# Moving four small exponentials from ScalarE to GpSimd in an attention and mixture kernel

## What was changed

The four exponentials leave ScalarE. GpSimd takes each as a power with a constant tile of e as base, read by broadcast over the eight experts. They stand at the same places of the list, now in GpSimd's queue.

```diff
+import math
...
+        euler = sb("euler", [P, TH])
...
             nc.gpsimd.memset(half_exp[:], -0.5).then_inc(sem("pool_step"), 1)
-            pool.wait_ge(sem("pool_step"), 3)
+            nc.gpsimd.memset(euler[:], math.e).then_inc(sem("pool_step"), 1)
+            pool.wait_ge(sem("pool_step"), 4)
...
+                elif step in ("exp_gate", "exp_router"):
+                    kind = step[4:]
+                    pool.wait_ge(sem(f"{kind}_shifted"), n[0] + 1)
+                    w = weights[:, half_tiles(n[0])]
+                    nc.gpsimd.tensor_tensor(w, euler[:].unsqueeze(2).broadcast_to([P, TH, E]), w,
+                                            ALU.pow).then_inc(sem(f"{kind}_exp"), 1)
...
-                elif step == "exp_gate":
-                    act.wait_ge(sem("gate_shifted"), n[0] + 1)
-                    w = weights[:, half_tiles(n[0])]
-                    nc.scalar.activation(w, w, ACT.Exp).then_inc(sem("gate_exp"), 1)
...
-                elif step == "exp_router":
-                    act.wait_ge(sem("router_shifted"), n[0] + 1)
-                    w = weights[:, half_tiles(n[0])]
-                    nc.scalar.activation(w, w, ACT.Exp).then_inc(sem("router_exp"), 1)
```

More of the change, by code:

```diff
@@ L433, in _ @@
                                         pattern=[[-DK0, HP]], channel_multiplier=1).then_inc(sem("pool_step"), 1)
-                pool.wait_ge(sem("pool_step"), 4 + 2 * a2)
+                pool.wait_ge(sem("pool_step"), 5 + 2 * a2)
                 nc.gpsimd.affine_select(out=own, in_=own, compare_op=ALU.is_ge, fill=0.0, base=DK0 - 1,
                                         pattern=[[DK0, HP]], channel_multiplier=-1).then_inc(sem("pool_step"), 1)
-                pool.wait_ge(sem("pool_step"), 5 + 2 * a2)
+                pool.wait_ge(sem("pool_step"), 6 + 2 * a2)
             def by_head(ap):
```

## What the kernel has to compute

```python
def _L0_ffn_ref(x, gate_w, gate_b, expert_w, expert_b):
    pooled = x.mean(axis=1)
    logits = pooled @ gate_w.T + gate_b
    topk_vals, _ = jax.lax.top_k(logits, K)
    masked = jnp.where(logits < topk_vals[:, -1:], -jnp.inf, logits)
    gates = jax.nn.softmax(masked, axis=-1)
    expert_out = jax.nn.gelu(jnp.einsum('bsd,eod->beso', x, expert_w) + expert_b[None, :, None, :], approximate=False)
    return jnp.einsum('be,beso->bso', gates, expert_out)
...
def _L1_ffn_ref(x, W1, b1, W2, b2, ln_gamma, ln_beta, Wr, br):
    h = (x - mu) * jax.lax.rsqrt(var + 1e-05) * ln_gamma + ln_beta
    logits = jnp.einsum('bsh,he->bse', h, Wr) + br
    probs = jax.nn.softmax(logits, axis=-1)
    ...
    pre = jnp.einsum('bsh,ehf->besf', x, W1s) + b1s[None, :, None, :]
    act = jax.nn.gelu(pre)
    y = jnp.einsum('besf,efh->besh', act, W2s) + b2s[None, :, None, :]
    return jnp.einsum('bse,besh->bsh', probs, y)
```

## Where the time went without the edit

| | |
|---|---|
| measured, median of three | 287.2 us |
| the profiled execution's own time | 286.99 us |
| its span | 285.2 us |
| busy PE / VectorE / ScalarE / GpSimd | 84% / 65% / 65% / 32% of the span |
| mean granted TensorE clock | 0.936 |
| table loads on ScalarE | 14 of 1.283 us, 2 of them ahead of the router's exponential |
| gate exponential (ScalarE, x2) | 0.22 us each, starts at 98.3 and 157.2 |
| router exponential (ScalarE, x2) | 0.23 us each, starts at 240.2 and 273.4 |
| VectorE's shift ahead of each | starts at 97.0, 156.9, 239.3, 272.4, 0.19 us |
| VectorE's first use of each | starts at 100.2, 158.8, 240.5, 273.7 |
| last three lines on VectorE | the last sum of shares at 281.35, 1.14 us |

### Profiler output for the unedited kernel

One profiled execution on the slowest core, in us unless ns is written; L12 is line 12 of the kernel. 1 busy time (PEld: TensorE's weight loads), 2 busy tenths in 40 slices (PEclk: granted clock), 3 DMA queues, 4 the chain that ended last, 5 costly groups with the idle time before them and its releaser, 6 DMA issues. The chain is left out here.

```text
span 285.2 us, 4087 instructions
## 1 busy us (share of the span) xinstructions
PE 240.9 (84%) x1456; PEld 144.1 (51%) x1456; DVE 184.8 (65%) x498; ACT 185.1 (65%) x204; POOL 91.8 (32%) x66
## 2 busy tenths in 40 slices
PE   0899999889998999976739999579339999999893
PEld 0554597544757753463214437136322444859483
DVE  3746589678798338787984697955139386824333
ACT  1378677468977858458567899877743358970470
POOL 2257570243422021711152555333102034551100
PEclk9999989999997899999977999969956999999998
DMA  7998200000000000000000000000000000000101
GB/s 175 298 264 167 67 2 0 0 2 0 2 3 0 0 2 0 0 0 3 0 0 0 1 0 2 0 0 5 0 2 0 0 0 2 0 0 2 38 2 37
DMA packets 12906, 7.70 MB, mean 27 GB/s; under 512 B 3003, under 2 KB 12246, under 8 KB 12758
## 3 DMA queue, kind: packets, MB, share of 16 engines
q1 hardware_dynamic: 12886, 7.44, 10.4%
HBM read 6.91 MB, written 0.52 MB: 26 GB/s over the span
## 5 line engine op out<-in xcount | busy, mean ns | idle before, releaser
L575 ACT ACTIVATE below<-ranked_w,trial 128x2048 bf16<-128x2048 f32 (+1 forms) x31 | 61.9, 1997 | 13.6 <-DVE trial L751 13.4
L465 POOL TENSOR_TENSOR work<-work,row_max 128x1024 f32<-128x1024 f32 x16 | 30.6, 1909 | 22.8 <-DVE row_max L701 22.8
L1229 PE MATMUL big<-vo_w,ctx_T 128*64 128x512 f32 x128 | 34.7, 694 | 0.0
L447 POOL TENSOR_TENSOR rstd<-var_eps,half_exp 128x4 f32<-128x4 f32 x12 | 12.1, 1009 | 66.9 <-DVE var_eps L654 66.9
L1193 PE MATMUL big<-ctx_T,qk_w 128*128 128x512 f32 x64 | 33.0, 639 | 0.0
L484 ACT ACTIVATE wide<-big 128x1024 f32<-128x1024 f32 x16 | 16.1, 1022 | 18.6 <-PE big L1229 13.9
L477 POOL TENSOR_TENSOR work<-work,row_inv 128x1024 f32<-128x1024 f32 x8 | 15.3, 1908 | 34.7 <-DVE row_inv L973 34.7
L1051 PE MATMUL small<-signs,groups 128*128 128x1 f32 x62 | 10.8, 244 | 16.8 <-ACT below L575 16.8
L484 ACT ACTIVATE keys<-big 128x1024 f32<-128x1024 f32 x17 | 17.3, 1019 | 10.3 <-PE big L1193 8.2
L1051 PEld LDWEIGHTS small<-signs,groups 128*128 128x128 f32 x62 | 10.4, 206 | 26.7 <-issue 19.8
L472 POOL TENSOR_TENSOR work<-work,gates 128x1024 f32<-128x1024 f32 x8 | 15.5, 1943 | 23.2 <-ACT work L484 23.2
(11 more groups left out here) (193 smaller groups left out, 456.1 us busy)
## 6 DMA issues: line engine op xcount, KB each, us to landing
ranked_w<-in_L_ffn_W_dram SPq DMA_DIRECT2D x4, 256.0 KB, 6.9
ctx_tok<-in_ctx_dram SPq DMA_DIRECT2D x1, 512.0 KB, 4.2
xt<-in_x_dram SPq DMA_DIRECT2D x1, 512.0 KB, 5.0
raw<-in_L_xattn_Wo_dram SPq DMA_DIRECT2D x1, 512.0 KB, 4.2
raw<-in_L_xattn_Wq_dram SPq DMA_DIRECT2D x1, 512.0 KB, 5.1
raw<-in_L_xattn_Wk_dram SPq DMA_DIRECT2D x1, 512.0 KB, 6.5
w<-in_L_xattn_W_dram SPq DMA_DIRECT2D x2, 256.0 KB, 7.6
expert_w<-in_L_ffn_expert_w_dram SPq DMA_DIRECT2D x1, 512.0 KB, 8.6
```

Of the source, the lines that this page charges most:

```text
L465: nc.gpsimd.tensor_tensor(buf, buf, by_head(row_max[:, t]), ALU.subtract).then_inc(sem(f"shifted{step[-1]}"), 1)
L575: nc.scalar.activation(below[:], searched(r), ACT.Sign, bias=trial[:, r:r + 1], scale=-0.5 / bit_of(r), accum_out=signs[:, r:r + 1]).then_ ...
L1229: ins = nc.tensor.matmul(ps[KEYS * h2:KEYS * h2 + KEYS, j], ctx_T[:, at:at + KEYS], heads_j, start=True, stop=True)
```

## A guess before measuring

The prediction took TensorE to bound the kernel where the change acts. Saving about 0, delays of 6, 5, 2 and 2.2 us sum to 15; some 3 won back leaves about 12, so 299 us, range 288 to 306.

## On the chip

Change in run time: +5.5%.

The changed kernel's median is 304.82 us (301.15 to 306.54) beside 287.19 us before; the ratio is 1.0546 with a 95% interval of 1.0497 to 1.0595, about 15.7 us on 287.2. The ratio, here and in the experiments, is not that of the medians, as executions with a disturbed clock are left out of it. The profiled execution took 303.4 us, its span is 301.7 us, 16.5 us over that of before. In the rows PE is TensorE, PEld its weight loads, DVE VectorE, ACT ScalarE and POOL GpSimd.

A forecast was written before the change was run, and what follows sets the result against it.

The forecast's parts named there:

- The gain is nothing: ScalarE's exponentials: only two table loads of 1.28 us vanish, PE doesn't wait for them, saving worth about 0.
- The power is paid by the column: GpSimd's power: paid by the element, 0.23 us a column, 32 columns about 7.3 us where ScalarE took 0.23.
- First router half: Power from 239.5 to 246.9 delays the shift of score tile 6, VectorE's sums, the scaling and PE's transposes: 6 us.
- Second gate half: Power ends near 164.5; scalings begun at 159.0 wait, PE's transposes at 162.0 slip by about 5 us.
- First gate half: VectorE goes on at 104.6 instead of 100.2; the last attention tile is late by 2 us.
- Last router half: Shares come at 281.0 instead of 274.6; two closing passes of 1.87 us follow, the end moves by 2.2.
- 3 us won back where engines catch up: Over the whole kernel, some 3 us of the 15 us sum are recovered, leaving about 12.
- the rebate: The some 3 us taken off the 15 us sum because engines catch up.
- The strongest way to the other side: GpSimd's power mostly a fixed start: 32 columns take 1.3 us, time 287.8 us; chance of within 2% was 0.24.

## Looking back

### Why the prediction was right, and which of its terms were off

The main cause of the 5.5% is the length of GpSimd's power, 5.42 us on 128x32 where ScalarE needed 0.23, at two of its four places: the second gate half and the first router half. There the scalings of the attention scores stand behind it, and PE's transposes behind those. With products of 0.24 us in place of the powers, at the same places, the kernel took 286.76 us (ratio to before 0.9982, 0.9935 to 1.0028). With the powers at only these two places, it took 300.59 us (1.0521, 1.0403 to 1.0638), and with all four 304.82 (1.0546). Each stage alone costs its part: with the two powers of the gate alone on GpSimd the ratio to before was 1.0203 (1.0074 to 1.0333), with the router's alone 1.0271 (1.0161 to 1.0381).

- **The gain is nothing.** It was argued that only two table loads vanish and that PE doesn't wait for them. Right: the loads went from 14 to 12, and the kernel with products, which has the same 12, is no faster than before, to within 0.7%.
- **The power is paid by the column.** Right in kind, too high in size. The prediction took a memset's 0.10 us as the start, and so 0.23 us a column and 7.3 us in all. Measured at five widths, the start is 0.39 us and a column 0.157 us, so the power takes 5.4 us. A memset's time was no measure of a power's start.
- **First router half, 6 us predicted.** The path was named rightly: the shift of tile 6 queued behind the power, VectorE stuck before the sums, the scaling late, PE's transposes late. The same matmuls came 7.7 us later behind this place than ahead of it, though the power was shorter than assumed: PE waited 5.1 us and then worked 5.1 us at a granted clock of 0.51, 1.2 GHz, until it was back at 1.00. In the wait is also 1.5 us that was not in the sum: a small product of VectorE behind the power took 1.63 us in place of 0.17 and ended just after GpSimd's own product, which the power had pushed to the same moment. With products in place of the powers it took 1.63 as well, and there the time was that of before.
- **Second gate half, 5 us predicted.** Again the right path and too small a size: the stage grew by 7.4 us. PE's wait for the scalings was 2.45 us, the 16 transposes behind it took 1.7 us more at a granted clock of 0.54, and a wait that the prediction did not name added 1.28: the experts' weighing and VectorE's sums came late, so the next decision of the threshold search came late, and PE idled for ScalarE's sign pass. Those three make the 5.4 us by which PE is later at that point. The other 2 us came further down, between 197 and 216 us, where PE stood on no work of GpSimd. In the trace of the kernel with only the two costly powers the same matmuls get no later there, so it is not shown that they belong to the power.
- **First gate half, 2 us predicted.** It cost 0. VectorE took up the gate's weights at 101.75, and the eviction it owed PE next (before: at 103.72, the end of a wait of 2.67 us) kept its distance to the trace before: -1.00 us ahead of the power, -1.01 behind. The assumed 7.3 us would have reached past that wait, 5.42 don't.
- **Last router half, 2.2 us predicted.** It cost 0.3. The shares came 4.5 us later relative to PE, the first closing pass 2.0 later, but the second had waited 1.71 us for PE before and absorbed nearly all of it.
- **3 us won back where engines catch up.** The opposite happened. This is the step of the sum that failed: it priced each wait by its own length and left out what PE does after one. PE's busy time for the same 1456 matmuls rose from 240.9 to 248.9 us. Terms too high (the two cheap places, the power's length) and a term left out (the clock) nearly cancelled, and so 12 us stood where the ratio makes it 15.7. That the terms before the rebate add up to 15 us, near the measured loss, is luck: 6 and 5 us were predicted where 7.7 and 7.4 were measured, 2 and 2.2 where it was 0 and 0.3.
- **The strongest way to the other side**, a power of 1.3 us that is mostly a fixed start, is refuted by the powers measured at five widths; the kernel with products of 0.24 us shows that an operation short enough there gives the time of before.

PE's lower clock after a wait is seen in the two stretches behind its new waits for GpSimd, 0.54 and 0.51. The Trainium skill ("TensorE: Matmul & The Clock Gate", What's actually happening) describes a gate that passes 1.2 GHz when TensorE is idle and 2.4 GHz when it is busy; in these two stretches the trace agrees. In the kernel with products, which lacks these waits, PE's granted clock was 1.00 in the router stage, and its busy time in the whole 241.2 us. Not every fall of the clock comes from a power: the gate stage had a mean of 0.93 before the change and 0.96 with products.

Moving the two costly powers in the queues gave 298.26 us (1.0408, 1.0321 to 1.0495). The router's place could be mended (PE's wait fell from 5.1 to 1.1 us, the cost of the place from 7.7 to 1.3), the gate's not, it cost about 9.5 us there: with the scalings ahead of the power, the experts' weighing came late, and PE idled 6.43 us further down.

### What to carry to other kernels

A small elementwise function moved to another engine has to be priced at its width and by that function, not by the engine's share of free time: GpSimd was busy for 32% of the span, and four instructions of 5.42 us still cost 5.5%. Ask at each place what stands behind the instruction in its own queue and in its consumer's queue, and whether TensorE is reached; two of four places with the same instruction cost next to nothing and two cost nearly all. And where TensorE is the bound, add to a new wait of some microseconds the work that follows it at half the clock: here the wait of 5.1 us cost 7.7. Follow the late result past the first wait, too: in the gate stage it reached TensorE a second time through VectorE and ScalarE, for 1.28 us, and for 6.43 us when the power stood at a place that spared the first wait.

### What the runs showed of the hardware

- GpSimd's power on 128 partitions of f32: 0.39 us plus 0.157 us a column, from 1 to 32 columns, nearly the same for the exponents -0.5 and -3.7 (at 4 columns 1.02 and 1.17 us). A product of 32 columns took 0.24 us, one of 1024 columns 1.91; a power's column costs some 90 times that of a product (0.157 us against (1.91 - 0.24) / 992 = 0.0017).
- A table load of ScalarE took 1.28 us in every trace here, as the Trainium skill has it ("ScalarE: Activation LUTs", What ACT_TABLE_LOAD costs: about 1283 ns). Here both vanished loads lay where ScalarE had slack.
- After an idle time of 5.1 us TensorE worked 5.1 us at a granted clock of 0.51; after one of 2.45 us, 3.6 us at 0.54.
- A small product of VectorE lasted as long as GpSimd's product beside it: on 128x4 it took 1.63 us, from 253.62 to 255.25, beside GpSimd's from 253.33 to 255.23, and 0.17 us where GpSimd had none; on 128x32 one took 1.88 us, from 163.50 to 165.38, beside GpSimd's that ended at 165.33, and 0.13 before the change. The traces show that they ended within 0.05 us of each other, not why.
